# Fused transformer block on eight cores: work moved across the end of the attention phase

### Which function is being tuned?

```
# x: (4, 1024, 256) float32; 16 heads of 16, 4 key/value heads; each core owns 512 rows
xn = layernorm(x)
x  = x + attention(xn)              # causal, rotary, softmax; then @ wo.T + bo
       + xn @ binarized(weight).T + bias
xn = layernorm(x)
# gated running mean
q, k, v = split(rms(xn) @ w_qkv.T);  q, k = rms(q), rms(k);  w = exp(k)
y  = sigmoid(q) * cumsum(w * v) / (cumsum(w) + 1e-6)
u, g = split(y @ w_swiglu.T)
a  = xn + (u * silu(g)) @ w_out.T
# MLP of width 2048, weights as 4-bit codes with a scale per 32 inputs
f  = (gelu(xn @ Wg.T) * (xn @ Wu.T)) @ Wd.T
x  = x + a + f
```

### What was edited?

The dequantization of slices 0 and 1 is cut into pieces that stand in items 5 and 6, between the maxima; slice 1's lower half goes from GpSimd to VectorE. ScalarE's upper halves of both slices stand in item 6. The attention rows of the previous item are split one key tile earlier in item 6. The second own projection stands at key tile 1, first head, of item 7, with the statistics right behind it; the first two norm scales follow in item 7. The transposition of the normalised rows goes ahead of the last two weighings, and the up and gate products of step 0 go into `phase_a2`, behind them. In `phase_b` TensorE starts with the products of step 1, and slice 2 is dequantized behind step 0's multiplication.

```diff
-OWN_OUT_AT = {(NI - 1, 0, G - 1): 0, (NI - 1, 1, G - 1): 1}
+OWN_OUT_AT = {(NI - 1, 0, G - 1): 0, (NI - 1, 1, 0): 1}
...
+def attention_at(n):
+
+    return TC - 2 if n == NI - 2 else TC - 1
...
-SLICE_AT = {(NI - 2, 3): 0}
+PIECES_AT = {(NI - 3, 5, 3): (0, 1), (NI - 3, 6, 1): (2,), (NI - 3, 6, 3): (3,), (NI - 2, 0, 1): (4, 5, 6, 7)}
+HI_AT = {(NI - 2, 0): 0, (NI - 2, 1): 1}
+LO_AT, LO_BY_VECTOR_AT = (NI - 2, 3), (NI - 2, 1, 3)
+NORM_SCALES_AT = (NI - 1, 1)
...
-EARLY_LOADS = 3
+EARLY_LOADS = 4
...
+def lo_by_vector(nc, dve, early, i):
+    hi, lo = early["ring"][split_slot(i)]
+    dve.wait_ge(early["slice_hi"], i + 1)
+    nc.vector.tensor_tensor(lo, early["bits"][i % 2].bitcast(F32), f32(hi), ALU.subtract).then_inc(early["lo_by_vector"], 1)
...
-                    if k == GROUPS - 1:
-                        norm_scales(nc, pool, early, kept["half"], OWN, TURN_F)
...
-                    if n and j == TC - 1:
+                    if n and j == attention_at(n):
                         attention_lo(nc, pool, early, ah, al, n - 1)
-                    if (n, j) in SLICE_AT:
-                        lo_of_slice(nc, pool, early, SLICE_AT[n, j])
-            lo_of_slice(nc, pool, early, 1)
+                    if (n, j) == LO_AT:
+                        lo_of_slice(nc, pool, early, 0)
+                    if (n, j) == NORM_SCALES_AT:
+                        norm_scales(nc, pool, early, kept["half"], OWN, TURN_F)
...
-                    if n and j == TC - 1:
+                    if n and j == attention_at(n):
                         attention_hi(nc, act, early, ah, n - 1)
-                    if (n, j) in SLICE_AT:
-                        hi_of_slice(nc, act, early, SLICE_AT[n, j])
-            hi_of_slice(nc, act, early, 1)
+                    if (n, j) in HI_AT:
+                        hi_of_slice(nc, act, early, HI_AT[n, j])
             x_hi(nc, act, early, TURN_F, columns, early["xfh"])
...
+            turn_rows(nc, pe, early, TURN_F, columns, lambda t, k: early["xn"][:, t, k, :], ident)
             for k in range(GROUPS - LAG, GROUPS):
                 weigh(k)
-            turn_rows(nc, pe, early, TURN_F, columns, lambda t, k: early["xn"][:, t, k, :], ident)
+            pe.wait_ge(early["x_hi_done"], KE)
+            for i in range(2):
+                wait_slice(pe, early, i)
+                hi, lo = early["ring"][i]
+                for k in range(KE):
+                    nc.tensor.matmul(first_ug[:, i, :], hi[:, k, 0:P], early["xfh"][:, k, :], start=k == 0, stop=False)
+                    nc.tensor.matmul(first_ug[:, i, :], lo[:, k, 0:P], early["xfh"][:, k, :], start=False, stop=False)
+            pe.wait_ge(early["x_lo_done"], KE)
+            for i in range(2):
+                for k in range(KE):
+                    mm_ = nc.tensor.matmul(first_ug[:, i, :], early["ring"][i][0][:, k, 0:P], early["xfl"][:, k, :],
+                                           start=False, stop=k == KE - 1)
+            mm_.then_inc(early["ug_ready"], 1)
...
+                        for piece in PIECES_AT.get((n, j, i), ()):
+                            dequantize_piece(nc, dve, early, piece // DQ, piece % DQ)
+                        if (n, j, i) == LO_BY_VECTOR_AT:
+                            lo_by_vector(nc, dve, early, 1)
                         if (n, j, i) in OWN_OUT_AT:
                             out_unit(OWN_OUT_AT[n, j, i])
-                if n == NI - 2:
-                    for i in range(EARLY_SLICES):
-                        dequantize(nc, dve, early, i)
-            dve.wait_ge(unit_done, count.unit)
-            statistics(nc, dve, early, x1, OWN, TURN_F)
+                            if OWN_OUT_AT[n, j, i]:
+                                dve.wait_ge(unit_done, count.unit)
+                                statistics(nc, dve, early, x1, OWN, TURN_F)
...
+            x_lo(nc, dve, early, TURN_F, columns, early["xfh"], early["xfl"])
             normalise(NI - 1)
-            x_lo(nc, dve, early, TURN_F, columns, early["xfh"], early["xfl"])
...
-            hi_of_slice(nc, act, early, EARLY_SLICES)
...
+                if u == 0:
+                    hi_of_slice(nc, act, early, EARLY_SLICES)
...
+            up_gate(1)
             for u in range(STEPS + SUM_LAG):
-                if u < STEPS:
+                if 1 < u < STEPS:
                     up_gate(u)
...
-            dequantize(nc, dve, early, EARLY_SLICES)
             for u in range(STEPS):
                 times_up(u)
+                if u == 0:
+                    dequantize(nc, dve, early, EARLY_SLICES)
```

More of the change, by code:

```diff
@@ L780, in early_buffers @@
     out_weights = [ks[:, i, 2:4, :].rearrange("p a (m e) -> p (a m) e", e=E) for i in range(2)]
-    return {"qkvh": sb("qkvh", [P, KE, 3 * E], F32R), "qkvl": sb("qkvl", [P, KE, 3 * E], F32R),
+    return {"ps": ctx.enter_context(nc.psum_tensor("early_ps", [P, 8, CW], F32)),
+            "qkvh": sb("qkvh", [P, KE, 3 * E], F32R), "qkvl": sb("qkvl", [P, KE, 3 * E], F32R),
             "swh": sb("swh", [P, KE, 2 * DFF], F32R), "swl": sb("swl", [P, KE, 2 * DFF], F32R),
@@ L791, in early_buffers @@
             "codes_in": [sem(f"codes_in{i}") for i in range(2)],
-            "dq": sem("dq"), "slice_hi": sem("slice_hi"), "slice_lo": sem("slice_lo"), "slice_whole": sem("slice_whole"),
+            "dq": sem("dq"), "slice_hi": sem("slice_hi"), "slice_lo": sem("slice_lo"), "lo_by_vector": sem("lo_by_vector"),
+            "ug_ready": sem("ug_ready"), "slice_whole": sem("slice_whole"),
             "ln": sem("ln"), "ln_pool": sem("ln_pool"), "rows_scaled": sem("rows_scaled"),
@@ L808, in load_slice, with dequantize_piece, dequantize @@
                      scales[a:a + 1].to_broadcast([BLOCK_ROWS, CW])).then_inc(arrived, 16)
-def dequantize(nc, dve, early, i):
+def dequantize_piece(nc, dve, early, i, piece):
     bits, dq = early["bits"][i % 2], early["dq"]
     at = i * DQ
[L815 to L820, removed]
-                                ALU.arith_shift_right).then_inc(dq, 1)
[L822 to L828, removed]
+    if piece == 0:
+        dve.wait_ge(early["codes_in"][i % 2], (i // 2 + 1) * LOADS)
+        if i >= 2:
+            wait_slice(dve, early, i - 2)
+    if piece < NIBBLES:
+        nc.vector.tensor_scalar(bits[:, piece, :], early["codes"][:, i % 2, :], 28 - 4 * piece, 3, ALU.logical_shift_left,
+                                ALU.arith_shift_right).then_inc(dq, 1)
+    elif piece == 2:
+        dve.wait_ge(dq, at + 2)
+        nc.vector.tensor_scalar(bits, bits, CODE_BITS, None, ALU.bitwise_and).then_inc(dq, 1)
+    else:
+        dve.wait_ge(dq, at + 3)
+        nc.vector.scalar_tensor_tensor(bits.bitcast(F32), bits.bitcast(F16)[:, :, 1::2], F16_SCALE,
+                                       early["scale_rows"][:, i % 2:i % 2 + 1, :].to_broadcast([P, NIBBLES, CW]),
+                                       ALU.mult, ALU.mult).then_inc(dq, 1)
+def dequantize(nc, dve, early, i):
+    for piece in range(DQ):
+        dequantize_piece(nc, dve, early, i, piece)
 def is_down(i):
@@ L843, in wait_slice @@
         engine.wait_ge(early["slice_whole"], i // 3 + 1)
+    elif i == 1:
+        engine.wait_ge(early["lo_by_vector"], 1)
     else:
-        engine.wait_ge(early["slice_lo"], i - i // 3 + 1)
+        engine.wait_ge(early["slice_lo"], i - i // 3 + 1 - (i > 1))
 def hi_of_slice(nc, act, early, i):
@@ L968, in phase_a2 @@
         ah, al = (early["ah"], sb("ah", [P, KE, CW], F32R)), (early["al"], sb("al", [P, KE, CW], F32R))
-        ps = ctx.enter_context(nc.psum_tensor("t_ps", [P, 8, CW], F32))
+        ps = early["ps"]
         BANKS_S, BANK_O = (4, 5, 7), 6
-        columns = ps[:, 4:6, :]
+        columns, first_ug = ps[:, 0:2, :], ps[:, 2:4, :]
         unit_ready, unit_done = sem("unit_ready"), sem("unit_done")
@@ L1018, in _ @@
                         load_slice(sp, early, packed, i)
-            load_slice(sp, early, packed, 2)
+            for i in range(2, EARLY_LOADS):
+                load_slice(sp, early, packed, i)
         @block.gpsimd
@@ L1308, in phase_b @@
         sums, carry = sb("sums", [P, 2, KE]), sb("carry", [P, 2, KE])
-        ps = ctx.enter_context(nc.psum_tensor("b_ps", [P, 8, CW], F32))
+        ps = early["ps"]
         BANK_UG, BANK_OUT = 2, 6
@@ L1319, in phase_b @@
         yh_done, yl_done = sem("yh_done"), sem("yl_done")
-        ug_ready, act_done, f_done, fh_done, fl_done = (sem(n) for n in ("ug_ready", "act_done", "f_done", "fh_done", "fl_done"))
+        act_done, f_done, fh_done, fl_done = (sem(n) for n in ("act_done", "f_done", "fh_done", "fl_done"))
+        ug_ready = early["ug_ready"]
         prefix_ready, prefix_added = sem("prefix_ready"), sem("prefix_added")
@@ L1515, in up_gate @@
             def up_gate(u):
-                if u == 0:
-                    pe.wait_ge(early["x_lo_done"], KE)
                 if u >= 2:
```

### What did one profiled run look like?

One profiled execution on the slowest core, in us unless ns is written; L12 is line 12 of the kernel. 1 busy time (PEld: TensorE's weight loads), 2 busy tenths in 40 slices (PEclk: granted clock), 3 DMA queues, 4 the chain that ended last, 5 costly groups with the idle time before them and its releaser, 6 DMA issues. The chain is left out here.

```text
span 356.7 us, 4721 instructions; the slowest of 8 cores (352.3 to 356.7 us)
## 1 busy us (share of the span) xinstructions
PE 317.1 (89%) x1782; PEld 222.7 (62%) x1782; DVE 241.5 (68%) x327; ACT 185.0 (52%) x329; POOL 113.8 (32%) x110
## 2 busy tenths in 40 slices
PE   0697978789999999979999784999999999999996
PEld 0475756464655655635544443878877886888885
DVE  5887536778897686875535989699757899921113
ACT  1449552044678586747876752355159922163221
POOL 5333210002262411713402566329113033055330
PEclk9998989879999999989999996899999999999999
DMA  6700000030000101001220100323131220011001
GB/s 176 244 0 1 2 0 2 24 125 3 2 2 0 62 0 37 24 1 44 64 74 1 45 17 14 88 62 83 53 111 51 61 74 0 0 24 36 0 2 59
DMA packets 9966, 14.86 MB, mean 42 GB/s; under 512 B 2356, under 2 KB 5176, under 8 KB 9944
## 3 DMA queue, kind: packets, MB, share of 16 engines
q1 hardware_dynamic: 9944, 14.57, 14.2%
HBM read 13.97 MB, written 0.52 MB: 41 GB/s over the span
## 5 line engine op out<-in xcount | busy, mean ns | idle before, releaser
L676 DVE TENSOR_REDUCE kept_mx<-t_ps 128x2 f32<-128x1024 f32 x64 | 62.6, 1019 | 20.9 <-PE t_ps L661 19.6
L1078 ACT ACTIVATE t_pr<-t_ps 128x512 f32<-128x512 f32 (+3 forms) x128 | 49.5, 438 | 43.9 <-PE t_ps L1150 42.2
L1150 PE MATMUL t_ps<-kept_qs,kept_ks 128*128 128x512 f32 (+3 forms) x192 | 62.0, 391 | 5.0 <-ACT t_pr L1078 2.1
L1043 POOL TENSOR_SCALAR_AFFINE_SELECT t_pr<-t_pr 128x512 f32<-128x512 f32 x32 | 21.5, 672 | 98.9 <-ACT t_pr L1078 98.9
L661 PE MATMUL t_ps<-kept_ks,kept_qs 128*128 128x512 f32 (+3 forms) x160 | 48.6, 387 | 4.7 <-DVE kept_mx L676 4.6
L1150 PEld LDWEIGHTS t_ps<-kept_qs,kept_ks 128*128 128x128 f32 x192 | 34.8, 193 | 27.3 <-ACT t_pr L1078 15.8
L1075 ACT ACTIVATE t_pr<-t_ps,kept_prefix 128x512 f32<-128x512 f32 x64 | 39.3, 690 | 12.9 <-PE t_ps L1150 12.5
L1602 DVE TENSOR_TENSOR b_gg<-b_ps,b_gg 128x512 f32<-128x512 f32 x24 | 16.3, 680 | 39.1 <-ACT b_gg L1405 39.1
L661 PEld LDWEIGHTS t_ps<-kept_ks,kept_qs 128*128 128x128 f32 x160 | 28.4, 200 | 22.9 <-DVE kept_mx L676 17.7
L1134 PE MATMUL t_ps<-t_pr,kept_vv 128*32 128x512 f32 (+3 forms) x384 | 40.9, 498 | 1.8 <-POOL t_pr L1043 1.5
L1405 ACT ACTIVATE b_gg<-b_ps 128x512 f32<-128x512 f32 x24 | 14.3, 596 | 35.4 <-PE b_ps L57 35.3
(11 more groups left out here) (219 smaller groups left out, 635.7 us busy)
## 6 DMA issues: line engine op xcount, KB each, us to landing
early_stage<-in_w_swiglu SPq DMA_DIRECT2D x4, 512.0 KB, 4.1
early_stage<-in_gu_codes SPq DMA_DIRECT2D x8, 256.0 KB, 2.6
early_stage<-in_gu_scales SPq DMA_DIRECT2D x64, 32.0 KB, 2.0
a_xb<-in_x SPq DMA_DIRECT2D x2, 512.0 KB, 8.1
early_stage<-in_dn_codes SPq DMA_DIRECT2D x4, 256.0 KB, 2.6
early_stage<-in_dn_scales SPq DMA_DIRECT2D x32, 32.0 KB, 2.1
b_raw_out<-in_w_out SPq DMA_DIRECT2D x2, 512.0 KB, 4.0
a_raw<-in_w SPq DMA_DIRECT2D x1, 960.0 KB, 8.8
```

Of the source, the lines that this page charges most:

```text
L676: return nc.vector.tensor_reduce(dst, scores, AX_X, ALU.max)
L1043: nc.gpsimd.affine_select(out=d, in_=d, compare_op=ALU.is_ge, fill=0.0, base=0, pattern=[[0, G], [1, P]], channel_multiplier=-1)\
L1078: nc.scalar.activation(pr[:, k % P_SLOTS, i, off:CW], ps[:, score_bank(G * k + i), off:CW], ACT.Exp, scale=float(D) ** -0.5).then_inc(exp_ ...
L1150: nc.tensor.matmul(ps[:, score_bank(u), off:CW], ks[:, i % 2, g, kt * P:kt * P + P], qs[:, 2 * g + i // 2, c * CW + off:c * CW + CW], star ...
```

### How fast was the old version?

| what | value |
|---|---|
| measured, median of 3 runs | 357.84 us |
| the profiled execution's own time | 358.47 us |
| its span on the slowest core (core 4) | 356.7 us |
| spans of the eight cores | 352.3 to 356.7 us |
| PE busy, share of the span | 317.1 us, 89% |
| DVE busy | 241.5 us, 68% |
| ACT busy | 185.0 us, 52% |
| POOL busy | 113.8 us, 32% |

### What was expected?

The prediction took TensorE to be starved by other engines' chains around the second block's start. Reaching the own-key projection near 230 instead of 233.81 gains about 4 us, less 0.5 for extra work: 354.3 us, range 351.3 to 357.6.

### Did it help?

Change in run time: -0.75%.

| what | value |
|---|---|
| kernel after, median of 5 runs | 356.22 us (355.49 to 356.49) |
| kernel before beside it, median of 5 runs | 358.8 us (357.6 to 359.31) |
| ratio after / before | 0.9925, 95% interval 0.9906 to 0.9945 |
| the profiled execution's own time | 355.75 us |
| its span on the slowest core (core 6) | 354.0 us |

By the ratio the change gains 2.7 us (358.8 x 0.0075). The forecast was a gain of 3.5 us; the measured time lies in the forecast's range, and the sign was right. The kernel before measured 358.8 us beside it, 1.0 us above the 357.84 us from which the forecast was counted, so the gain is compared by the ratio and not by 354.3 against 356.22 us.

The account below looks back on a forecast made before the run.

Parts of the forecast that it names:

- the forecast's range: Whole kernel: a predicted time of 354.3 us, with a range of 351.3 to 357.6 us.
- That TensorE was starved by the other engines around the block's end: Around the second block's start: TensorE busy only 1.82, then 4.17 of 6 us, waiting for chains on other engines.
- Its four terms: Second block before the own-key projection: step 1's products at most 5 us, prefix projection 3, transposition 1, split 2.
- That the first block would end 1 us earlier: End of attention: last weighings and step 0's twelve products done near 220 us, a gain of about 1 us.
- That row scaling would start 2 us earlier and take 1 us less: Before the rows' transposition: earlier statistics and quieter GpSimd turn the rows near 214.5 to 215 instead of 217.62 us.
- The deduction of 0.5 us: Items 5 and 6: 0.5 us subtracted for ScalarE's extra slice copy and VectorE's dequantization pieces.
- That the gain would reach the end: Behind the own-key projection: TensorE is nearly always busy, so the gain of about 4 us should reach the end.
- The sum: Own-key projection near 230 instead of 233.81 us: about 4 us gained, less 0.5 for extra work, leaves 3.5.
- The way to the other side: Last two items: pieces and statistics delay weighings, attention ends 3 us later, time 360 us; slower by over 0.5%: 0.10.

### Why was the forecast right in sign and size, and which of its steps were not?

The main cause of the measured gain: between the second block's start and the own-key projection (TensorE's first product on the split rows) 9.1 us pass instead of 12.4, on every core. Two paths lay there, and both had to become shorter. One was the chain of VectorE and ScalarE, with the dequantization of slice 2 ahead of the first gate. With only that slice put back the stretch took 12.6 us and the time was 1.0076 of the kernel before. The other was TensorE's work, of which step 0's twelve products ran at half clock. With only slice 2 moved, in the kernel before, TensorE was busy without a gap and the kernel gained 0.9 us. The arrangement of the last attention items is the third part: with all of it put back, the twelve products of step 0 fit ahead of the block's end only at a price of 3.8 to 4.7 us, and the time was 1.0079 of the kernel before. In both runs that came out slower than the kernel before, a part of the loss (1.3 to 2.8 us) lies behind the projection, where the clock was low.

The place of the twelve products is the part that is shown least. With them alone put back behind the block's start, the time was 0.9949 of the kernel before, 0.9 us above the changed kernel, and the two intervals overlap; the stretch took 10.9 to 12.1 us on six cores and 9.3 us on the two whose clock stayed full.

Point by point:

- That TensorE was starved by the other engines around the block's end: right, and the step that held best. The forecast put the stretch from the second block's start to the own-key projection at about 10 us; it measured 9.1. Its four terms, estimates, were step 1's products (at most 5 us), the prefix projection (3), the transposition (1) and the split of the rows (2); they add up to 11 at most, not 10. On core 6 of the kernel after they measured 2.8, 2.8, 1.0 and a wait of 2.4 us. The first was too large because step 1's products ran at 2.4 GHz; twelve such products took 5.0 us in the kernel before, at 1.2 GHz.
- That the first block would end 1 us earlier: this step failed. Counted from the transposition of item 6's row maxima, the second block starts at 36.4 us before and 36.4 to 36.5 after. The forecast had read the granted clock of 0.50 in the stretch after the last scores and did not ask where a low clock would lie in the new order. It moved. In the changed kernel TensorE has waits of 0.3 to 0.9 us in item 6 and one of 1.2 us in item 7, and the clock falls to 1.2 GHz in item 6 on five cores and in item 7 on three. Where it did not fall, on two cores of the kernel with step 0's products put back and on one core of the kernel with slice 2 put back, the second block started at 33.7 to 33.8 us. With TensorE's gaps filled by 17 useless products it started at 34.6 us on all cores and the time was 0.987 of the kernel before, 2.0 us below the changed kernel. So the new order saves 2.6 us where the clock stays full, 0.9 of them because the transposition of the rows then takes 1.06 us and not 1.97, and the clock's fall in item 6 or 7 took them back. What stays open is what decides whether the clock falls: those three cores had the same waits in item 6 as the others, and the kernel before has waits of 0.3 to 0.9 us in item 6 with a full clock on all eight cores.
- That row scaling would start 2 us earlier and take 1 us less, so that the rows are turned 2.6 to 3.1 us earlier: they are turned only 1.3 to 2.0 us earlier. On the five cores whose clock falls in item 6, scaling starts 0.2 us later than before (29.1 us after the row maxima's transposition against 28.9), and the whole advance comes from its length, 1.76 us instead of 3.64. On the three whose clock falls in item 7 it starts 2.5 us earlier (26.4), but TensorE, at half clock, reaches the transposition only at 30.6. On the three cores with a full clock named above the rows are turned 4.0 us earlier.
- The deduction of 0.5 us for the extra work in items 5 and 6 was in fact 0.94 us at item 7's row maxima (11.56 us after item 6's instead of 10.62). ScalarE's copy of slice 0, 1.05 us long, stands between item 6's exponentials, and TensorE waits 0.88 us for the exponential behind it:

```profile
195.56 1.05 ACT L876 ACTIVATE kept_qs<-early_stage 128x1024 fp32r<-128x1024 f32 x1
...
197.05 0.60 PE L1146 MATMUL early_ps<-kept_ident,kept_mm 128*4 128x128 f32 x4 [0.88 <-ACT t_pr L1106]
```

- That the gain would reach the end: true on five cores (119.6 us from the own-key projection to the last product, as before). On three the clock fell again behind TensorE's 2.4 us wait ahead of that projection, and they lost 1.6 us. The forecast, for which TensorE was nearly always busy behind this point, had nothing for this.
- The sum: 4 us less 0.5 were forecast; 3.3 us at the own-key projection less 0 to 1.6 us behind it came out, 2.7 us by the ratio. The term that was mis-sized is the first block's end, 1 us forecast against 0. That the sum came near is in part luck: this miss and the loss behind the projection stand against a stretch that came out 0.9 us shorter than forecast.
- The way to the other side that the forecast named, statistics ahead of the normalisation holding up weighings: the weighings are indeed held up, and the last exponentials end 3.3 to 4.0 us later than before. But they don't bind. With the statistics put behind the normalisation the last exponentials end 1.3 us earlier, but the kernel was 2.3 us slower than the changed one, since the transposition of the rows came 1.6 us later for the same clock.

The Trainium skill, page TensorE: Matmul & The Clock Gate, section "A second HAM failure mode: psum-queue depth-cycling", tells of a kernel whose TensorE idled briefly and often between groups of products, and whose clock went down and up in turn. The trace of the changed kernel agrees: no wait ahead of the fall in item 6 was longer than 0.9 us.

### What carries over to other kernels?

When a profile shows a stretch at half clock, ask where the change will send it: here the low clock moved from the end of attention into its last two items, and it took back all of the 2.6 us that the moved work had saved. Where two engines' paths run side by side, price both before a move: with only slice 2 moved the first gate ended 4.3 to 5.5 us earlier, and the kernel gained 0.9 us, since TensorE's own work came next. And compare cores by the distance from a common event: offsets of up to 4.8 us between cores hide effects of 2 us, while the distances repeat within 0.1 us where the clock is the same, and show what the clock alone does.

### What did the runs show of the hardware that was not expected?

- 17 products of no use made the kernel 2.0 us faster, in a stretch where TensorE waits for ScalarE, by keeping the granted clock at 1.00 (ratio 0.987 against 0.9925, both to the kernel before). The intervals, 0.9832 to 0.9908 (from three runs) and 0.9906 to 0.9945, just touch; the second block's start, 34.6 against 36.4 us after the row maxima's transposition on all cores, is the firmer number.
- The same program gets its low clock in different places on different cores of one execution: in item 6 on cores 1, 2, 4, 5 and 6, and in item 7 and again at the own-key projection on cores 0, 3 and 7. A stretch of low clock in item 6 or 7 cost 2.6 us at the second block's start, one behind the own-key projection 1.6 us.
- VectorE's first two operations of slice 2's dequantization take 2.67 us beside a GpSimd addition of 2.68 us, and the same two of the next slice 0.75 us with GpSimd idle. Row scaling took 3.64 us in the kernel before (from 213.92 on core 4), beside GpSimd's 2.38 us for the lower half of slice 1, and 1.76 us once VectorE had that work. The Trainium skill, page SBUF — State Buffer, section "Terms", states that the two engines share a pair of ports which one of them holds for a whole instruction while the other is blocked. The trace agrees in these two cases, rows of core 6 of after and of core 4 of before:

```profile
224.46 2.68 POOL L1423 TENSOR_TENSOR kept_x<-kept_x,early_xn 128x1024 f32<-128x1024 f32 x1 [0.55 <-DVE kept_vv L936]
...
225.09 2.67 DVE L833 TENSOR_SCALAR early_stage<-early_stage 128x512 int32<-128x512 int32 x2
...
232.05 0.75 DVE L833 TENSOR_SCALAR early_bits<-early_stage 128x512 int32<-128x512 int32 x2
```

```profile
214.39 2.38 POOL L862 TENSOR_TENSOR kept_qs<-early_bits,kept_qs 128x1024 fp32r<-128x1024 f32 x1
```
